# Folding a layer's output weights with pairs of fp16 numbers, and laying them out later

## Chip, cores and metric

One core of a Trainium2 chip runs the whole program. The metric is the device time of one execution in microseconds (us), from the first to the last instruction with what lies around them. A profile of one execution shows what each engine did: PE (TensorE), ACT (ScalarE), DVE (VectorE), POOL (GpSimd) and SP (SyncE, here a queue of transfers only).

## What is computed

Two images of 128 x 128 points with 96 channels. The first layer, after a group normalisation, is an attention over channels:

```python
qkv = conv1x1(x, w_qkv) + b_qkv
qkv = depthwise_conv3x3(qkv, w_dw) + b_dw
q, k, v = split(qkv)                      # per head: 24 channels x 16384 points
q, k = q / norm(q), k / norm(k)
attn = softmax((q @ k.T) * temperature)   # 24 x 24 for each head
out = conv1x1(attn @ v, w_out) + b_out
x = x + out
```

A second layer (searching for similar channels in shifted patches, `motif_grams` and `motif_terms`) follows. The change does not touch it.

## The kernel before

Each image goes through `attention`, `motif_grams` and `motif_terms` one after the other; `b` is the image. `prepare` runs once, ahead of the first. In `attention` each engine has its own program, written out by hand in order; semaphores are the only link between them.

**First convolution.** q and k come from one 3x3 convolution with folded weights `wa`, `wb`, `wc`, written in the form that makes two rows of output out of four products (lines 0 to 3 of a transformed input, lines 1 and 2 the inner ones, 0 and 3 the outer ones). The 32 units are four rows each, and a unit has two pairs of rows `n = 2u, 2u + 1`. For each pair PE makes the inner and the outer lines (L981) into one of two PSUM buffers, ACT copies the inner ones to `side` (L868), POOL adds and DVE subtracts them into `td` (L582, L626), DVE adds the outer ones to get `y` (L633), ACT rounds `y` to fp16 (L875, `qk_high`), DVE takes the rest (L640, `qk_low`), and PE multiplies the two into the Gram matrices (`grams`, L988), two pairs later. Beside it, for a unit three ahead, POOL makes the transformed input (`v_terms`, L574), ACT its fp16 high part (`high`, L842) and DVE its low part (`low_part`, L619, tile `low`). In the first image DVE also makes constants in units 2 to 9 (`constants`), at the head of a unit, so behind the last unit's `qk_low`.

**Fold.** v is never computed: its convolution, the attention matrix and the output weights are folded into one 3x3 convolution. From the Gram matrices a short chain gives the 96x96 matrix `mix` (attention times output weights). Before, ACT lays out the v weights in fp32 in the first image, in units 4 to 15 (`lay_out`): `wv_u` has for each of 12 taps the v weights times the tap, padded to 160 columns, `wv_c` the rest and the bias rows. They serve both images. After `mix`, PE multiplies them by it line by line in the order `LINES` = (1, 2, 0, 3) (L1037 to L1047), into the PSUM banks `wide` and `rest`; for each line ACT rounds three pieces into the fp16 weights `wfa`, `wfb`, `wfc` (L924 to L926) and DVE takes two rests (L735, L738). Semaphore `att_act` counts ACT's steps, `wf_split` DVE's.

**Second convolution.** PE runs it over 32 units, again in inner and outer lines (L1057 to L1071); a line is seven products of 96 columns for each of the two row pairs. Each half raises `outs`. ACT waits for 2n+1 of `outs` and takes the inner lines (L932), POOL makes sums, DVE waits for 2n+2 and adds to the image. SP waits for 2m+2 and then loads again the input of unit 12+m (L516). Products of zeros (`add_zeros`) fill PE's waits in the chain before `mix`.

Of the kernel before, what the change touches and what calls it, by code (L numbers as in the profile page):

```python
# [59 lines left out]
WV = C + 64  # L60
V_TERMS = ((0, 2, ALU.subtract), (1, 2, ALU.add), (2, 1, ALU.subtract), (3, 1, ALU.subtract))
# [123 lines left out]
def prepare(nc, k, ins, x, img, att_sems):  # L185
# [4 lines left out]
    with ExitStack() as ctx:  # L190
# [61 lines left out]
        def _(pool):  # L252
# [32 lines left out]
            pool.wait_ge(zeroed, DIAG + 3)  # L285
            for first in (C, C + 3):
                nc.gpsimd.tensor_copy(k["wv_c"][:, :, first:first + 3], v_bias[:].rearrange("p (i v) -> p i v", v=3))
# [122 lines left out]
    + ("rows_ready0", "rows_ready1", "parts_in0", "parts_in1", "parts_in2", "saved0", "saved1", "saved2",  # L410
# [3 lines left out]
def attention(nc, b, k, x, img, shared, v_dram, x1_rows, x1_out, sems):  # L414
# [13 lines left out]
    with ExitStack() as ctx:  # L428
# [21 lines left out]
        mix = sb("mix", [C, C], F32)  # L450
# [11 lines left out]
         att_pe, att_act, wf_split, pivot_in, pivot_out, outs, o_s, o_t, o_a, evac) = (sems[n] for n in ATT_SEMS[:34])  # L462
        rows_ready = [sems[f"rows_ready{j}"] for j in range(2)]
# [139 lines left out]
        def _(dve):  # L603
# [79 lines left out]

            first_terms()
# [46 lines left out]
            dve.sem_inc(att, 1)  # L731
            for r, i in enumerate(LINES):
                taps = slice(3 * i, 3 * i + 3)
                dve.wait_ge(att_act, 3 + 3 * r + 1)
                nc.vector.tensor_tensor(wfb[0:C, taps, :], taps_of(wide[i])[0:C], wfa[0:C, taps, :], ALU.subtract  # L735
                                        ).then_inc(wf_split, 1)
# [96 lines left out]
        def _(act):  # L833
# [43 lines left out]
            def lay_out(t):  # L877

                i, d = divmod(t, 3)
                by = k["taps_v"][:, t:t + 1]  # L880
                for to, of in ((k["wv_u"][:, t, 0:C], slice(0, C)), (k["wv_u"][:, t, C:WV], slice(0, WV - C)),
                               (k["wv_c"][:, i, 32 * d:32 * d + 32], slice(64, C))):
                    nc.scalar.activation(to, k["w_v"][:, of], ACT.Identity, scale=by)
# [11 lines left out]
            for u in range(UNITS):  # L895
# [10 lines left out]
                if b == 0 and 4 <= u < 16:  # L906
                    lay_out(u - 4)
# [12 lines left out]
            nc.scalar.activation(mix[:, :], ps[0][0:C, 1, 0:C], ACT.Copy).then_inc(att_act, 1)  # L920
            for r, i in enumerate(LINES):
                taps = slice(3 * i, 3 * i + 3)
                act.wait_ge(att_pe, 4 + r)
                nc.scalar.activation(wfa[:, taps, :], taps_of(wide[i]), ACT.Copy).then_inc(att_act, 1)  # L924
                nc.scalar.activation(wfb[C:P, taps, :], taps_of(rest[i])[C:P], ACT.Copy).then_inc(att_act, 1)
                nc.scalar.activation(wfc[:, i, :], tail_of(rest[i])[0:XCR], ACT.Copy).then_inc(att_act, 1)  # L926
# [9 lines left out]
        def _(pe):  # L936
# [88 lines left out]
            add_zeros(ps_w[:, 1, :], 15)  # L1025
# [11 lines left out]
            for i in LINES:  # L1037
                for dx in range(3):
                    for bank, first in ((wide[i], 0), (rest[i], 32)):
                        nc.tensor.matmul(bank[:, C * dx:C * dx + C], k["wv_u"][:, 3 * i + dx, first:first + P], mix[:, :],  # L1040
                                         start=True, stop=True)
                centre = i in (1, 2)
                if centre:
                    nc.tensor.matmul(tail_of(rest[i])[0:XCR], k["last_row"][:, i - 1, :], k["b_out"][:, :], start=True,
                                     stop=False)
                nc.tensor.matmul(tail_of(rest[i])[0:XCR], k["wv_c"][:, i, :], mix[:, :], start=not centre, stop=True
                                 ).then_inc(att_pe, 1)  # L1047
# [741 lines left out]
def build(nc, x, w_qkv, b_qkv, w_dw, b_dw, temperature, w_out, b_out, out):  # L1789
# [5 lines left out]
    with ExitStack() as ctx:  # L1795
# [16 lines left out]
            wv_u=sb("wv_u", [C, 12, WV], F32), wv_c=sb("wv_c", [C, 4, XCR], F32),  # L1812
            last_row=sb("last_row", [1, 2, XCR], F32), minus_low=sb("minus_low", [P, 1], F32),
# [41 lines left out]
```

## Time and profile before

| | us |
|---|---|
| median of 3 runs (1470.74 to 1479.9) | 1471.12 |
| the profiled execution | 1469.96 |
| its span, first to last instruction | 1468.2 |
| PE busy in it | 1312.2 (89%) |
| DVE busy | 1142.1 (78%) |
| ACT busy | 886.8 (60%) |
| POOL busy | 654.3 (45%) |

The rows further down come from the same execution. Times count from the start of the span. A line of the timeline gives the start, the duration, the engine, the line of the kernel, the operation, what it writes and reads, how many, and in brackets the idle time before it and who ended it. In the first image the first convolution runs from about 57 to 253 us, the chain to `mix` to 262, the fold to 270, the second convolution to 354.

### The profile page before, as it was taken

How to read it: one execution, taken by the hardware profiler on the slowest of the kernel's cores; microseconds unless marked ns; L12 is line 12 of the kernel's file. 1: busy time of each engine (PE TensorE's matmuls, PEld its weight loads, DVE VectorE, ACT ScalarE, POOL GpSimd, SP SyncE). 2: the span in 40 equal slices, each digit the busy share in tenths (PEclk: the TensorE clock that was granted, in tenths of full speed). 3: DMA queues.
4: the chain of work that ended last, by engine and by line, in shares of the span. 5: the costliest groups of instructions: out<-in, count | busy, mean ns of one | idle time of the engine just before them, and what ended most of it. 6: DMA issues, size and time to landing. Idle time of an engine off the chain costs nothing. (4 is left out here: it accounts for less than half of the span.)

```text
span 1468.2 us, 34011 instructions
## 1 busy us (share of the span) xinstructions
PE 1312.2 (89%) x13586; PEld 1050.8 (72%) x13586; DVE 1142.1 (78%) x1896; ACT 886.8 (60%) x1013; POOL 654.3 (45%) x672
## 2 busy tenths in 40 slices
PE   3889998996999599999979999989959968999998
PEld 1788897996899355555549998979949954555554
DVE  6577777477873699999967777745877838999998
ACT  3566664311553399999955556532135409999996
POOL 4888894242220244434038998814422113344400
PEclk9999999998999699999999999999979978999999
DMA  5466632593225344464427865319405235274533
GB/s 213 125 185 199 204 110 54 155 310 113 88 75 230 114 136 119 140 163 94 121 97 251 253 209 166 89 30 278 107 1 216 109 109 169 77 188 107 149 72 103
DMA packets 75876, 210.27 MB, mean 143 GB/s; under 512 B 15306, under 2 KB 15414, under 8 KB 72646
## 3 DMA queue, kind: packets, MB, share of 16 engines
q1 hardware_dynamic: 61214, 158.10, 34.1%
q0 software_dynamic: 6720, 36.93, 9.5%
q10 hardware_dynamic: 7784, 13.07, 3.3%
q8 instruction: 107, 1.75, 0.5%
q14 instruction: 51, 0.42, 0.1%
HBM read 91.54 MB, written 67.04 MB: 108 GB/s over the span
## 5 line engine op out<-in xcount | busy, mean ns | idle before, releaser
L1780 PE MATMUL acc<-rnd,ident 128*128 128x376 f32 x1152 | 391.9, 484 | 13.6 <-ACT rnd L1757 13.6
L1780 PEld LDWEIGHTS acc<-rnd,ident 128*128 128x128 f32 x1152 | 216.9, 192 | 134.0 <-ACT rnd L1757 15.0
L956 PE MATMUL ps_a<-wa,shared 128*128 128x192 f16 x1536 | 296.7, 247 | 9.3 <-DMA xc<-low 7.4
L956 PE MATMUL ps_a<-wb,xb 128*128 128x192 f16 x1536 | 295.5, 246 | 0.0
L1752 ACT ACTIVATE rnd_m<-prod,plus_round,scale 128x1504 f32<-128x1504 f32 x144 | 235.7, 1637 | 40.3 <-DVE prod L1603 30.3
L1716 DVE SCALAR_TENSOR_TENSOR over<-prod,scale,rnd 128x1504 bf16<-128x1504 f32 x144 | 256.4, 1783 | 0.0
L574 POOL TENSOR_TENSOR vt<-z 96x256 f32<-96x256 f32 x248 | 253.2, 1041 | 3.6 <-ACT z L850 3.5
L1757 ACT ACTIVATE rnd<-rnd_m,minus_round 128x1504 f32<-128x1504 f32 x144 | 223.2, 1550 | 4.7
L1660 POOL DMA_INDIRECT near<-f_planes,index x42 | 120.4, 2866 | 148.5 <-DVE prod L1603 142.4
L956 PEld LDWEIGHTS ps_a<-wa,shared 128*128 128x128 f16 x1536 | 150.6, 98 | 12.3 <-DMA xc<-low 8.5
L956 PE MATMUL ps_a<-wfa,shared 128*128 128x96 f16 x1536 | 155.7, 206 | 3.2 <-issue 2.8
L956 PE MATMUL ps_a<-wfb,xb 128*128 128x96 f16 x1536 | 155.6, 205 | 0.0
L956 PEld LDWEIGHTS ps_a<-wb,xb 128*128 128x128 f16 x1536 | 150.6, 98 | 0.1
L956 PEld LDWEIGHTS ps_a<-wfa,shared 128*128 128x128 f16 x1536 | 139.4, 98 | 1.8 <-issue 1.8
L956 PEld LDWEIGHTS ps_a<-wfb,xb 128*128 128x128 f16 x1536 | 137.2, 98 | 2.4 <-issue 2.4
L1603 DVE TENSOR_TENSOR prod<-shared,near 128x1504 f32<-128x1504 f32 x72 | 123.8, 1719 | 15.0 <-DMA near<-near 7.9
L1603 DVE TENSOR_TENSOR prod<-shared,img 128x1504 f32<-128x1504 f32 x72 | 124.2, 1726 | 8.1 <-DMA img<-near 7.9
L582 POOL TENSOR_TENSOR td<-side 128x192 f32<-128x192 f32 x128 | 98.7, 771 | 66.7 <-ACT side L868 66.7
L956 PE MATMUL ps_a<-wc,xc 102*128 102x192 f16 x512 | 127.2, 248 | 0.0
L875 ACT ACTIVATE qk<-y_s 128x384 f16<-128x384 f32 x128 | 66.9, 523 | 97.6 <-DVE y_s L633 97.6
L1784 PE MATMUL acc<-over,minus_ident 128*128 128x376 bf16 x576 | 117.0, 326 | 9.6 <-DVE over L1716 9.6
L640 DVE TENSOR_TENSOR qk<-y_s,qk 128x384 f16<-128x384 f32 x128 | 88.5, 691 | 44.5 <-ACT qk L875 44.5
(344 smaller groups left out, 2450.7 us busy)
## 6 DMA issues: line engine op xcount, KB each, us to landing
xb<-shared ACTq DMA_DIRECT2D x64, 195.0 KB, 2.7
f_planes<-img SPq DMA_DIRECT2D x8, 1536.0 KB, 14.1
shared<-f_planes SPq DMA_DIRECT2D x16, 768.0 KB, 5.8
v_a<-shared SPq DMA_DIRECT2D x40, 260.0 KB, 2.7
v_b<-xb SPq DMA_DIRECT2D x40, 260.0 KB, 3.1
shared<-v_a SPq DMA_DIRECT2D x40, 260.0 KB, 4.8
xb<-v_b SPq DMA_DIRECT2D x40, 260.0 KB, 5.5
v_c<-xc SPq DMA_DIRECT2D x40, 195.0 KB, 3.3
```

The lines of the kernel that those rows point to most:

```text
L574: last = nc.gpsimd.tensor_tensor(out[:, i], row(p_), row(q_), op)
L582: nc.gpsimd.tensor_tensor(td[:, n % 2, 0], side[:, n % 2, 0], side[:, n % 2, 1], ALU.add).then_inc(t_made, 1)
L640: nc.vector.tensor_tensor(qk[:, n % 4, :, C2:2 * C2], y[:, n % 2], qk[:, n % 4, :, 0:C2], ALU.subtract).then_inc(qk_lo, 1)
L875: nc.scalar.activation(qk[:, n % 4, :, 0:C2], y[:, n % 2], ACT.Copy).then_inc(qk_hi, 1)
L956: mm = lambda a, w, first, end: nc.tensor.matmul(out(i), a, w, start=first, stop=end)
L1603: return vec.tensor_tensor(prod[:, n % PRODS], fv, nv, ALU.mult)
L1660: pool.indirect_dma_start((near2 if second else near)[:, s, cells], None, f_dram.rearrange("y (e o) -> (y e) o", o=1), bass.IndirectOffset ...
L1716: nc.vector.scalar_tensor_tensor(over[:, n % 2], prod[:, n % PRODS], scale[:, sh:sh + 1], rnd[:, n % RNDS], ALU.mult, ALU.is_lt).then_inc( ...
L1752: nc.scalar.activation(rnd_m[:, n % 2], prod[:, n % PRODS], ACT.Identity, bias=k["plus_round"][:, 0:1], scale=scale[:, sh:sh + 1]).then_in ...
L1757: nc.scalar.activation(rnd[:, n % RNDS], rnd_m[:, n % 2], ACT.Identity, bias=k["minus_round"][:, 0:1]).then_inc(rnd_done, 1)
L1780: nc.tensor.matmul(o(m), k["ident"][:, :], rnd[:, n % RNDS, BR * m:BR * m + BR, :], start=False, stop=False, skip_group_check=True)
L1784: last = nc.tensor.matmul(o(m), k["minus_ident"][:, :], over[:, n % 2, BR * m:BR * m + BR, :], start=False, stop=(sh == KK - 1), skip_grou ...
```

## The change

The laid-out weights become pairs of fp16 numbers, high and low, in the same bytes, and so do `mix` (times 64) and the output bias. A folded product is high x high + high x low + low x high, three fp16 products in place of one fp32 product. Laying out moves from units 4 to 15 to units 22 to 30 and is divided: DVE multiplies a line's weights by its taps into `v_w` (end of units 22, 24, 26, 28), ACT rounds them (end of units 23, 25, 27, 29), DVE takes the low parts (end of units 24, 26, 28, 30). After `mix` PE folds lines 1 and 2, then runs the inner lines of unit 0, folds lines 0 and 3, runs the inner lines of unit 1, and then the outer lines of units 0 and 1. ACT and DVE scale by 1/64 as they take the folded weights. `prepare` makes both parts of the bias rows on POOL.

```diff
@@ prepare, POOL
             for first in (C, C + 3):
-                nc.gpsimd.tensor_copy(k["wv_c"][:, :, first:first + 3], v_bias[:].rearrange("p (i v) -> p i v", v=3))
+                last = nc.gpsimd.tensor_copy(k["wv_c"][:, 0, :, first:first + 3], v_const)
+            last.then_inc(zeroed, 1)
+            pool.wait_ge(zeroed, DIAG + 4)
+            for first in (C, C + 3):
+                nc.gpsimd.tensor_tensor(k["wv_c"][:, 1, :, first:first + 3], v_const,
+                                        k["wv_c"][:, 0, :, first:first + 3], ALU.subtract)
@@ attention, pieces of a line i
+        LAY_FROM = 22
+        def laid_parts(i):
+            u_ = [k["wv_u"][:, s, 3 * i:3 * i + 3, :] for s in range(2)]
+            c_ = [k["wv_c"][:, s, i, 0:C].rearrange("p (d c) -> p d c", d=3) for s in range(2)]
+            return (([t[:, :, 0:C] for t in u_], v_w[:]), ([t[:, :, C:WV] for t in u_], v_w[:, :, 0:WV - C]),
+                    (c_, v_w[:, :, WV - C:C]))
@@ attention, DVE
+            def lay_product(i):
+                nc.vector.tensor_tensor(v_w[:], k["w_v"][:, 0:C].unsqueeze(1).to_broadcast([C, 3, C]),
+                                        k["taps_v"][:, 3 * i:3 * i + 3].unsqueeze(2).to_broadcast([C, 3, C]), ALU.mult
+                                        ).then_inc(v_product, 1)
+            def lay_low(i):
+                dve.wait_ge(laid, i + 1)
...
+                for to, of in laid_parts(i):
+                    last = nc.vector.tensor_tensor(to[1], of, to[0], ALU.subtract)
+                c.then_wait(last)
...
                 qk_low(2 * u + 1)
+                if b == 0 and LAY_FROM < u <= LAY_FROM + 8 and u % 2 == 0:
+                    lay_low((u - LAY_FROM) // 2 - 1)
+                if b == 0 and LAY_FROM <= u < LAY_FROM + 8 and u % 2 == 0:
+                    lay_product((u - LAY_FROM) // 2)
...
+            dve.wait_ge(att_act, 3)
+            nc.vector.scalar_tensor_tensor(mix[:, 1, :], ps[0][0:C, 1, 0:C], MSCALE, mix[:, 0, :], ALU.mult,
+                                           ALU.subtract).then_inc(mix_lo, 1)
...
                 dve.wait_ge(att_act, 3 + 3 * r + 3)
-                nc.vector.scalar_tensor_tensor(wfc[C:XCR, i, :], wfc[C:XCR, i, :], k["minus_low"][C:XCR, 0:1],
-                                               tail_of(rest[i])[C:XCR], ALU.mult, ALU.add).then_inc(wf_split, 1)
+                c.then_wait(nc.vector.tensor_scalar(wfc[C:XCR, i, :], wfc[C:XCR, i, :], k["minus_low"][C:XCR, 0:1],
+                                                    None, ALU.mult))
+                nc.vector.scalar_tensor_tensor(wfc[C:XCR, i, :], tail_of(rest[i])[C:XCR], 1.0 / MSCALE,
+                                               wfc[C:XCR, i, :], ALU.mult, ALU.add).then_inc(wf_split, 1)
@@ attention, ACT
-            def lay_out(t):
...
+            def lay_out(i):
...
+                act.wait_ge(v_product, i + 1)
+                for to, of in laid_parts(i):
+                    last = nc.scalar.activation(to[0], of, ACT.Copy)
+                last.then_inc(laid, 1)
...
-                if b == 0 and 4 <= u < 16:
-                    lay_out(u - 4)
+                if b == 0 and LAY_FROM < u <= LAY_FROM + 8 and u % 2 == 1:
+                    lay_out((u - LAY_FROM) // 2)
@@ attention, PE
-            add_zeros(ps_w[:, 1, :], 15)
+            add_zeros(ps_w[:, 1, :], 12)
...
             pe.wait_ge(att_act, 3)
-            for i in LINES:
+            pe.wait_ge(mix_lo, 1)
+            def fold(i):
+                terms = ((0, 0), (0, 1), (1, 0))
...
-            for lines in (INNER, OUTER):
+            def unit(n, lines, ready=None):
                 for j in range(2):
-                    last = conv(at(0, j), ORDER[0], slot_out[0], j, lines, wfa, wfb, wfc,
-                                ready=weights_in if j == 0 else None)
-                last.then_inc(outs, 1)
-            for n in range(1, UNITS):
+                    last = conv(at(n, j), ORDER[n], slot_out[n], j, lines, wfa, wfb, wfc,
+                                ready=ready if j == 0 else None)
+                return last
+            fold(1)
+            fold(2)
+            unit(0, INNER, weights_in).then_inc(outs, 1)
+            fold(0)
+            fold(3)
+            unit(1, INNER)
+            unit(0, OUTER, weights_in).then_inc(outs, 2)
+            unit(1, OUTER).then_inc(outs, 1)
+            for n in range(2, UNITS):
```

## Rows read from the trace of the kernel before

**Rows 1.** Span and mean granted clock of the core.
```profile
core 0: 1468.2 us, clock 0.964
```

**Rows 2.** Windows, second convolution, first image: length, busy by engine, PEclk, DMA, GB/s.
```profile
270.00:354.00 84.00, 78.76 (x1796) 77.68 (x1793) 53.96 (x195) 16.75 (x35) 35.53 (x62) 1.00 0.79 234
```

**Rows 3.** Timeline of the fold, first image, with SP's first two reloads.
```profile
262.34 0.25 ACT L920 ACTIVATE mix<-ps_a 96x96 f32<-96x96 f32 x1 [1.34 <-PE ps_a L1033]
262.64 1.58 PE L1040 MATMUL ps_a<-mix,wv_u 96*128 96x96 f32 x12 [0.33 <-ACT mix L920]
...
264.95 0.41 ACT L924 ACTIVATE wfa<-ps_a 128x288 f16<-128x288 f32 x1 [2.36 <-PE ps_a L1046]
...
265.39 0.45 DVE L735 TENSOR_TENSOR wfb<-ps_a,wfa 96x288 f16<-96x288 f32 x1 [3.77 <-ACT wfa L924]
...
265.81 0.25 ACT L926 ACTIVATE wfc<-ps_a 102x96 f16<-102x96 f32 x1
266.09 0.32 DVE L738 SCALAR_TENSOR_TENSOR wfc<-wfc,minus_low,ps_a 6x96 f16<-6x96 f16 x1 [0.25 <-ACT wfc L926]
...
269.82 0.21 PE L956 MATMUL ps_a<-wfa,shared 128*128 128x96 f16 x1
...
271.03 0.21 PE L956 MATMUL ps_a<-wfa,shared 128*128 128x96 f16 x1
...
272.73 0.33 SPq L519 DMA_DIRECT2D shared<-v_a  x1
...
275.14 0.32 SPq L519 DMA_DIRECT2D shared<-v_a  x1
```

**Rows 4.** Timeline, end of the first convolution, first image: DVE, ACT and PE's wait.
```profile
246.85 0.56 DVE L633 TENSOR_TENSOR y_s<-ps_a,td 128x384 f32<-128x384 f32 x1
247.44 0.52 ACT L875 ACTIVATE qk<-y_s 128x384 f16<-128x384 f32 x1 [1.50 <-DVE y_s L633]
247.87 0.47 ACT L868 ACTIVATE side<-ps_a 128x384 f32<-128x384 f32 x1
248.00 0.56 DVE L640 TENSOR_TENSOR qk<-y_s,qk 128x384 f16<-128x384 f32 x1 [0.59 <-ACT qk L875]
248.47 0.75 DVE L626 TENSOR_TENSOR td<-side 128x192 f32<-128x192 f32 x1
...
253.42 0.54 PE L988 MATMUL ps_g<-qk 128*96 128x192 f16 x4 [1.88 <-DVE qk L640]
```

**Rows 5.** One line's instructions: duration in ns (least, median, most), first and last start.
```profile
L883 ACT ACTIVATE wv_u<-w_v,taps_v x24: 331/347/360, 84.4 to 156.5; 96x96 f32<-96x96 f32 x12, 96x64 f32<-96x64 f32 x12
```

**Rows 6.** Timeline of DVE, first image: starts of `low`, one each unit, and a constant.
```profile
90.01 1.27 DVE L619 SCALAR_TENSOR_TENSOR low<-vt,mom_t,shared 96x1024 f16<-96x1024 f32 x1
...
92.33 1.11 DVE L664 TENSOR_SCALAR own_block<-iota,plane_f 128x9 f32<-128x9 f32 x2
...
97.47 1.27 DVE L619 SCALAR_TENSOR_TENSOR low<-vt,mom_t,shared 96x1024 f16<-96x1024 f32 x1
...
119.00 1.27 DVE L619 SCALAR_TENSOR_TENSOR low<-vt,mom_t,shared 96x1024 f16<-96x1024 f32 x1
...
125.11 1.27 DVE L619 SCALAR_TENSOR_TENSOR low<-vt,mom_t,shared 96x1024 f16<-96x1024 f32 x1
```

**Rows 7.** Timeline of DVE, units 25 and 29, first image: single instructions.
```profile
215.56 0.56 DVE L633 TENSOR_TENSOR y_s<-ps_a,td 128x384 f32<-128x384 f32 x1 [0.54 <-DVE td L626]
...
219.91 1.07 DVE L640 TENSOR_TENSOR qk<-y_s,qk 128x384 f16<-128x384 f32 x1
...
239.25 0.34 DVE L626 TENSOR_TENSOR td<-side 128x192 f32<-128x192 f32 x1
```

**Rows 8.** Timeline of PE, second convolution, first image: its longest stop.
```profile
333.04 0.20 PE L956 MATMUL ps_a<-wfa,shared 128*128 128x96 f16 x1 [2.11 <-issue]
```

**Rows 9.** Windows at the end of the first convolution, first image; columns as in Rows 2.
```profile
250.00:254.00 4.00, 1.73 (x17) 1.24 (x15) 2.34 (x4) 1.27 (x3) 0.59 (x1) 0.98 0.00 0
254.00:256.00 2.00, 2.00 (x9) 1.13 (x8) 0.01 (x1) 0.49 (x1) 0.00 (x0) 0.50 0.03 8
```

More of the change, by code:

```diff
@@ L60 @@
 WV = C + 64
+MSCALE = 64.0
 V_TERMS = ((0, 2, ALU.subtract), (1, 2, ALU.add), (2, 1, ALU.subtract), (3, 1, ALU.subtract))
@@ L449, in attention @@
         probs = sb("probs", [HH, 2, C], F32)
-        mix = sb("mix", [C, C], F32)
+        mix = sb("mix", [C, 2, C], F16)
+        v_w = sb("v_w", [C, 3, C], F32)
         dev_w = (y[:].rearrange("p s r o -> p (s r o)")[:, 0:20 * GN]
@@ L734, in _ @@
                 dve.wait_ge(att_act, 3 + 3 * r + 1)
[L735 to L736 removed]
+                nc.vector.scalar_tensor_tensor(wfb[0:C, taps, :], taps_of(wide[i])[0:C], 1.0 / MSCALE,
+                                               wfa[0:C, taps, :], ALU.mult, ALU.subtract).then_inc(wf_split, 1)
                 dve.wait_ge(att_act, 3 + 3 * r + 3)
[L738 to L739 removed]
+                c.then_wait(nc.vector.tensor_scalar(wfc[C:XCR, i, :], wfc[C:XCR, i, :], k["minus_low"][C:XCR, 0:1],
+                                                    None, ALU.mult))
+                nc.vector.scalar_tensor_tensor(wfc[C:XCR, i, :], tail_of(rest[i])[C:XCR], 1.0 / MSCALE,
+                                               wfc[C:XCR, i, :], ALU.mult, ALU.add).then_inc(wf_split, 1)
             def outer_rows(n):
@@ L875, in qk_high @@
                 nc.scalar.activation(qk[:, n % 4, :, 0:C2], y[:, n % 2], ACT.Copy).then_inc(qk_hi, 1)
-            def lay_out(t):
[L879 to L883, printed above, removed]
+            def lay_out(i):
+                if i == 0:
+                    nc.scalar.activation(k["b_split"][:, 0, :], k["b_out"][:, :], ACT.Copy, scale=MSCALE)
+                act.wait_ge(v_product, i + 1)
+                for to, of in laid_parts(i):
+                    last = nc.scalar.activation(to[0], of, ACT.Copy)
+                last.then_inc(laid, 1)
             act.wait_ge(turned, 1)
@@ L919, in _ @@
             act.wait_ge(att_pe, 3)
-            nc.scalar.activation(mix[:, :], ps[0][0:C, 1, 0:C], ACT.Copy).then_inc(att_act, 1)
+            nc.scalar.activation(mix[:, 0, :], ps[0][0:C, 1, 0:C], ACT.Copy, scale=MSCALE).then_inc(att_act, 1)
             for r, i in enumerate(LINES):
@@ L923, in _ @@
                 act.wait_ge(att_pe, 4 + r)
-                nc.scalar.activation(wfa[:, taps, :], taps_of(wide[i]), ACT.Copy).then_inc(att_act, 1)
-                nc.scalar.activation(wfb[C:P, taps, :], taps_of(rest[i])[C:P], ACT.Copy).then_inc(att_act, 1)
-                nc.scalar.activation(wfc[:, i, :], tail_of(rest[i])[0:XCR], ACT.Copy).then_inc(att_act, 1)
+                nc.scalar.activation(wfa[:, taps, :], taps_of(wide[i]), ACT.Copy, scale=1.0 / MSCALE).then_inc(att_act, 1)
+                nc.scalar.activation(wfb[C:P, taps, :], taps_of(rest[i])[C:P], ACT.Copy, scale=1.0 / MSCALE
+                                     ).then_inc(att_act, 1)
+                nc.scalar.activation(wfc[:, i, :], tail_of(rest[i])[0:XCR], ACT.Copy, scale=1.0 / MSCALE
+                                     ).then_inc(att_act, 1)
             for n in range(UNITS):
@@ L1036, in _ @@
             pe.wait_ge(att_act, 3)
-            for i in LINES:
+            pe.wait_ge(mix_lo, 1)
+            def fold(i):
+                terms = ((0, 0), (0, 1), (1, 0))
                 for dx in range(3):
                     for bank, first in ((wide[i], 0), (rest[i], 32)):
-                        nc.tensor.matmul(bank[:, C * dx:C * dx + C], k["wv_u"][:, 3 * i + dx, first:first + P], mix[:, :],
-                                         start=True, stop=True)
+                        for w_, m_ in terms:
+                            nc.tensor.matmul(bank[:, C * dx:C * dx + C], k["wv_u"][:, w_, 3 * i + dx, first:first + P],
+                                             mix[:, m_, :], start=(w_ == 0 and m_ == 0), stop=(w_ == 1))
                 centre = i in (1, 2)
                 if centre:
[L1044 to L1047, printed above, removed]
+                    for m_ in range(2):
+                        nc.tensor.matmul(tail_of(rest[i])[0:XCR], k["last_row"][:, i - 1, :], k["b_split"][:, m_, :],
+                                         start=(m_ == 0), stop=False)
+                for w_, m_ in terms:
+                    last = nc.tensor.matmul(tail_of(rest[i])[0:XCR], k["wv_c"][:, w_, i, :], mix[:, m_, :],
+                                            start=(not centre and w_ == 0 and m_ == 0), stop=(w_ == 1))
+                last.then_inc(att_pe, 1)
             def at(n, j):
```

11 lines of the change are left out of this document (8 added, 3 removed).

## Prediction

> **What bounds the kernel now.** I began with span and clock [rows 1]: one core, and the profiled execution (1469.96 us, span 1468.2) stands for the runs, whose median of 1471.12 lies 2.9 us above that span; I add differences to the median. Then the windows by stage [rows 2]: the second convolution of the first image keeps PE busy for 78.8 of 84 us, at the full clock. What starts that convolution earlier moves nearly everything after it, because the next stage waits for its statistics. The same stages come once more, for the second image.
>
> Third, the timeline of the fold [rows 3]. The reader is to see a chain: ACT copies `mix` at 262.34, PE folds four lines from 262.64 on, ACT rounds each line with three instructions (264.95 to 266.06 for the first), DVE subtracts, and only when all four folds are issued does PE reach its first convolution product at 269.82. The fold is 7.18 us of PE time in a row. Last, the end of the first convolution [rows 4]. There PE is not the limit: DVE runs `y_s`, waits 0.59 us for ACT's rounding of it, runs `qk`, and goes straight on to the next `td`. At the very end PE stands still for 1.88 us until DVE's `qk` comes. So every piece of DVE work put into this tail is on the path, and so is ACT work that goes ahead of `side`.
>
> **Laying out, moved to units 22 to 30 (first image only).** Removed: 36 small ACT instructions in units 4 to 15 [rows 5]. I price that at nothing: a unit that holds three of them still takes 6.11 us, from one `low` to the next (119.00 to 125.11) [rows 6], no longer than the rest. POOL, PE and DVE cover them. If that cover is wrong, the gain is at most 0.7 us in all.
>
> Added on DVE, at the end of even units: a 96x288 product, and a unit or two later three subtractions 288, 192 and 96 wide. A 288-wide one takes 0.45 us [rows 3], a 384-wide one 0.56 and starts its successor after 0.47 [rows 4]; so I take 0.4 for the product and 0.36 + 0.26 + 0.25 + 0.05 for wait = 0.9 for the three. That is 0.4 us in unit 22, 1.3 in each of 24, 26 and 28, 0.9 in unit 30. Behind them in DVE's queue stand `td` and `y_s` of the next pair of rows; for these wait ACT's rounding, then `side`, POOL's half of `td`, and PE, which needs the bank free.
>
> The trace holds this very situation. In unit 6 the kernel puts its constants in the same place, two of them 1.11 us together, with a small one ahead 1.27 [rows 6]. That unit lasts from 90.01 to 97.47, 7.46 us: 1.35 more than 6.11. So DVE work there is paid in full, not hidden. The units 22 to 26 have up to 0.54 us of DVE idle time before `y_s` in some rounds [rows 7], so I take 0.2 for unit 22 and 1.0 each for 24 and 26 (bounds 0.1 to 0.4 and 0.5 to 1.4). In the tail nothing covers them: 1.3 for unit 28 (0.8 to 1.3). In unit 30 a delayed `td` may find POOL idle and shrink from 0.75 us [rows 4] towards the 0.34 it takes elsewhere [rows 7]: 0.7 (0.4 to 0.9).
>
> In the tail the ACT part counts too. It stands behind the rounding of an odd unit and ahead of the next `side`, which now follows the rounding at once (247.44, 247.87), and DVE's `td` at 248.47 waits for that `side` [rows 4]. Three copies 288, 192 and 96 wide take 0.41 (a 288-wide one) + about 0.33 + 0.25 (a 96-wide one) [rows 3], about 0.9 with their overlap. In units 23, 25 and 27 POOL or DVE is later anyway: nothing. In unit 29: 0.8 (0.4 to 0.9). Sum of this part: 0.2 + 1.0 + 1.0 + 1.3 + 0.8 + 0.7 = 5.0 us later (2.6 to 6.3), once.
>
> One more row bears on it: `qk` on DVE takes 1.07 us in unit 25, where POOL makes its terms beside it, and 0.56 in the tail [rows 4, 7]. The Trainium skill, page "SBUF — State Buffer", section "Who interferes with whom", says that a VectorE instruction with two SBUF inputs contends with a GpSimd instruction that reads SBUF, and that the first to start holds the port to its end; the trace agrees (1.07 against 0.56). By that rule the new product and subtractions of units 22 to 26 would push POOL's terms as well, and these units would cost the full 3.0 instead of 2.2, a sum of 5.8.
>
> **The fold itself (both images).** Each fp32 product becomes three of fp16, but an fp32 one is two PE instructions: 12 in 1.58 us for six products [rows 3]. Fp16 products with 96 columns go at 1.21 us for 28 (269.82 to 271.03), 0.0432 each. A centre line has 18 + 2 + 3 = 23 of them, 0.99 us; an outer one 21, 0.91. Four lines take 3.8 instead of 7.18. But only the first line is on the path as PE work; after it ACT and DVE are.
>
> Step by step from `mix` (262.34): ACT done 262.59; the new wait for the low half adds one DVE instruction, 0.3, so PE starts at 262.97. Line 1 has been folded by 263.96, plus 0.2 for the last product to land; ACT rounds it 264.17 to 265.28 (1.11 as now); DVE then has a scaling, about 0.17, a wait and the add of 0.32 [rows 3], where it had the add alone: ready at 265.87. PE meanwhile folded line 2 and stands idle 0.9. Line 2 is rounded by 266.4 and ready at 267.0; PE idles again 0.8. Inner products of unit 0 end at 267.9. Folds of lines 0 and 3 end at 268.8 and 269.7, the inner products of unit 1 at 270.9. ACT rounds line 0 from 269.05 and line 3 to 271.28; with DVE line 3 is ready at 271.87, so PE idles 0.7 in unit 0's outer products, which end at 272.8, and unit 1's at 274.0. Now: unit 1's end shows as SP's second issue at 275.14 [rows 3], which follows the last product's start by about the 0.2 of one product: 274.95. So 1.0 us earlier per image (0.3 to 1.6), 2.0 for both.
>
> What is moved with it: SP's first reload waits for unit 0's two halves, 272.73 now, then about 272.95, as the inner half of unit 1 goes ahead. It is needed twelve units later, so 0.2 us costs nothing; the second reload comes 1.0 earlier. ACT's `side` of units 0 and 1 goes behind the rounding of lines 0 and 3, as now. The three zero products taken out before the fold hide behind DVE's sums: nothing. POOL's four small instructions more in the preparation come while it has time in hand before the weights' rounding: nothing.
>
> **A term without a size.** In the second convolution PE stops now and then between two products with no releaser, at worst for 2.11 us [rows 8]. About 28 more products per image change where such stops fall: between 2 us less and 2 us more, taken as 0.
>
> **Sum.** +5.0 - 2.0 + 0 + 0 = +3.0 us: 1471.1 + 3.0 = 1474.1. My bounds for the three terms together: 2.6 - 0.7 - 3.2 - 2 = -3.3, and 6.3 - 0.6 + 2 = +7.7.
>
> **Rivals.**
> 1. The moved laying out fits into DVE's idle time, as the 0.59 us waits suggest (two in each unit). Against it: the order on DVE is fixed and the new work stands after `qk`, not in those waits; and unit 6 paid in full. Then -2.0 alone: 1469.1. Chance 0.22.
> 2. All that PE saves per image, 7.18 - 3.8 - 0.3 for the low half = 3.1 us, reaches the end. Against it: ACT's 1.11 us per line. 5.0 - 6.2 = -1.2: 1469.9. Chance 0.06.
> 3. The fold gains nothing, because the waits for the low half and for DVE's extra step eat it: +5.0, 1476.1. Chance 0.08.
> 4. The slower side by a mechanism of its own: PE's three idle stretches in the fold bring its granted clock from full to half. At the end of the first convolution it fell: 0.98 in 250 to 254, 0.50 in 254 to 256, with PE busy only 1.73 of the 4 us before [rows 9]. In the new fold PE would be busy for 2.3 of the 4 us from 263 to 267: more, but not by much. If it falls at about 267 and six us pass at half the clock, 3 us are lost per image: 1471.1 + 3.0 + 6.0 = 1480.1. It decides only if it falls. The Trainium skill, page "TensorE: Matmul & The Clock Gate", section "What's actually happening", says that the throttled state is the default and activity releases it; the trace agrees in the 0.50 after the idle tail. Chance 0.12.
>
> My forecast has 0.52.
>
> **Numbers.** The likeliest is 1474, its own range 1471 to 1478. Rivals 1 and 2 lie below, so the range starts at 1468; it ends at 1479, the upper bound of the sum, and leaves out about 0.13. One per cent, 14.7 us, is about what a measurement here can tell from no change. Even a fold that cost nothing in both images saves only 14.4 us, so faster by that much is nearly excluded: 0.01. Slower by so much needs the clock to fall in the tail, in the fold and for longer than the trace shows: 0.03. Within 1%: 0.96.
>
> **What would show it.** Right: `low` of units 24 to 28 over a us late in the first image and not in the second; `side` late behind the copies of unit 29; PE's wait for the last `qk` longer; the second reload about 1 us earlier after `mix` in both images. Wrong: units 22 to 30 as long as now, a first product waiting on something other than ACT and DVE, or a granted clock of 0.5 between `mix` and the first reload.

## The result, and the profile after

The changed kernel takes 1481.68 us in the median of 20 runs, the kernel before 1472.55 in 20 runs beside it: ratio 1.0065, interval 1.0045 to 1.0084, some 9.6 us more. The forecast was 3.0 more, and the range ended 8 above the median of before; the result lies beyond it. The profiled execution is one of the slower: 1486.7 us, with this span and clock [rows 1]:

```profile
core 0: 1485.0 us, clock 0.959
```

I follow the time through three stretches that can be marked in both traces: from the `low` of unit 22 to ACT's copy of the sums (`gram`), from `mix` to the `side` of unit 2 in the second convolution (the third `side`), and from there to the last `side`. Before, in the first and the second image: 54.18 and 54.36, 14.02 and 14.02, 75.90 and 72.27 us. After: **62.77** and 54.56, **15.63** and **13.65**, 78.83 and 72.33. The marks of the first image, before (its `mix` stands in [rows 3]) and then after (its `low` and `mix` stand further down):

```profile
200.14 1.27 DVE L619 SCALAR_TENSOR_TENSOR low<-vt,mom_t,shared 96x1024 f16<-96x1024 f32 x1
254.32 0.49 ACT L910 ACTIVATE gram<-ps_g 96x384 f32<-96x384 f32 x1 [1.54 <-PE ps_g L1016]
276.36 0.49 ACT L932 ACTIVATE side<-ps_a 128x384 f32<-128x384 f32 x1 [1.92 <-PE ps_a L956]
```

```profile
262.45 0.49 ACT L953 ACTIVATE gram<-ps_g 96x384 f32<-96x384 f32 x1 [1.88 <-PE ps_g L1061]
286.12 0.49 ACT L977 ACTIVATE side<-ps_a 128x384 f32<-128x384 f32 x1 [1.93 <-PE ps_a L1001]
```

So the end of the first convolution takes 8.6 us more, in the first image only. DVE's timeline shows where; it answers [rows 6, 7]:

```profile
199.68 1.28 DVE L636 SCALAR_TENSOR_TENSOR low<-vt,mom_t,shared 96x1024 f16<-96x1024 f32 x1
...
201.88 0.84 DVE L703 TENSOR_TENSOR v_w<-w_v,taps_v 96x288 f32<-96x288 f32 x1
...
206.68 1.27 DVE L636 SCALAR_TENSOR_TENSOR low<-vt,mom_t,shared 96x1024 f16<-96x1024 f32 x1
...
212.91 1.27 DVE L636 SCALAR_TENSOR_TENSOR low<-vt,mom_t,shared 96x1024 f16<-96x1024 f32 x1
...
215.11 0.64 DVE L711 SCALAR_TENSOR_TENSOR b_split<-b_out_s,b_split 1x96 f16<-1x96 f32 x1
215.67 0.71 DVE L714 TENSOR_TENSOR wv_u<-v_w,wv_u 96x288 f16<-96x288 f32 x2
216.31 0.24 DVE L714 TENSOR_TENSOR wv_c<-v_w,wv_c 96x96 f16<-96x96 f32 x1
216.58 0.87 DVE L703 TENSOR_TENSOR v_w<-w_v,taps_v 96x288 f32<-96x288 f32 x1
217.38 0.87 DVE L643 TENSOR_TENSOR td<-side 128x192 f32<-128x192 f32 x1
...
221.42 1.27 DVE L636 SCALAR_TENSOR_TENSOR low<-vt,mom_t,shared 96x1024 f16<-96x1024 f32 x1
...
229.72 1.11 DVE L714 TENSOR_TENSOR wv_u<-v_w,wv_u 96x288 f16<-96x288 f32 x2
230.75 0.78 DVE L714 TENSOR_TENSOR wv_c<-v_w,wv_c 96x96 f16<-96x96 f32 x1
231.56 0.86 DVE L703 TENSOR_TENSOR v_w<-w_v,taps_v 96x288 f32<-96x288 f32 x1
...
244.03 0.71 DVE L714 TENSOR_TENSOR wv_u<-v_w,wv_u 96x288 f16<-96x288 f32 x2
244.67 0.24 DVE L714 TENSOR_TENSOR wv_c<-v_w,wv_c 96x96 f16<-96x96 f32 x1
244.95 0.45 DVE L703 TENSOR_TENSOR v_w<-w_v,taps_v 96x288 f32<-96x288 f32 x1
```

The reader is to see the same instruction at two prices. The product takes 0.84 to 0.87 us in units 22, 24 and 26, and 0.45 in unit 28; the small subtraction 0.24 or 0.78; the pair of wide ones 0.71 or 1.11. From one `low` to the next unit 22 lasts 7.00 us (6.11 before), unit 24 8.51 (6.23 before). POOL's timeline for the same times:

```profile
209.64 1.41 POOL L591 TENSOR_TENSOR vt<-z 96x256 f32<-96x256 f32 x2
...
214.73 0.90 POOL L599 TENSOR_TENSOR td<-side 128x192 f32<-128x192 f32 x1
215.60 2.44 POOL L591 TENSOR_TENSOR vt<-z 96x256 f32<-96x256 f32 x2
...
229.34 0.90 POOL L599 TENSOR_TENSOR td<-side 128x192 f32<-128x192 f32 x1
...
230.47 1.64 POOL L591 TENSOR_TENSOR vt<-z 96x256 f32<-96x256 f32 x2
...
243.07 0.63 POOL L599 TENSOR_TENSOR td<-side 128x192 f32<-128x192 f32 x1 [1.66 <-ACT side L910]
247.28 0.59 POOL L599 TENSOR_TENSOR td<-side 128x192 f32<-128x192 f32 x1 [3.58 <-ACT side L910]
```

POOL runs beside the dear ones and rests between 243.70 and 247.28, beside the cheap ones. The dear ones end just behind an instruction of POOL's: `b_split` at 215.75, 0.12 us after `td` (215.63); the product at 232.42, 0.31 us after the last `vt` (232.11). In one group POOL waits instead: the subtractions at 215.67 are cheap though POOL runs, and its two `vt` beside them and the product take 2.44 us, where two take 1.41 at 209.64.

Second, the fold. Its timeline in the first image answers [rows 3]:

```profile
270.49 0.25 ACT L963 ACTIVATE mix<-ps_a 96x96 f16<-96x96 f32 x1 [1.34 <-PE ps_a L1078]
270.76 0.25 DVE L770 SCALAR_TENSOR_TENSOR mix<-ps_a,mix 96x96 f16<-96x96 f32 x1 [1.00 <-ACT mix L963]
271.16 0.93 PE L1090 MATMUL ps_a<-mix,wv_u 96*128 96x96 f16 x18 [0.71 <-DVE mix L770]
...
272.62 0.41 ACT L967 ACTIVATE wfa<-ps_a 128x288 f16<-128x288 f32 x1 [1.88 <-PE ps_a L1098]
...
274.04 0.26 DVE L780 SCALAR_TENSOR_TENSOR wfc<-ps_a,wfc 6x96 f16<-6x96 f32 x1
...
274.45 0.24 PE L1001 MATMUL ps_a<-wfa,shared 128*128 128x96 f16 x1 [0.35 <-DVE wfc L780]
...
279.55 0.41 ACT L967 ACTIVATE wfa<-ps_a 128x288 f16<-128x288 f32 x1 [4.30 <-PE ps_a L1098]
...
283.69 0.33 SPq L536 DMA_DIRECT2D shared<-v_a  x1
...
285.07 0.37 SPq L536 DMA_DIRECT2D shared<-v_a  x1
```

PE reaches its first convolution product 3.96 us after `mix` starts, where it took 7.48 before. But then ACT, which has to round lines 0 and 3, stands idle for 4.30 us, because PE folds line 0 only behind unit 0's inner products. The second reload comes 14.58 us after `mix` (12.80 before). And the granted clock falls; windows of 2 us from `mix`, columns as in [rows 2], first image:

```profile
270.49:272.49 2.00, 1.33 (x25) 1.23 (x26) 0.25 (x1) 0.24 (x1) 0.00 (x0) 1.00 0.03 8
272.49:274.49 2.00, 1.65 (x26) 1.35 (x24) 0.96 (x3) 1.42 (x4) 0.00 (x0) 0.68 0.00 0
274.49:276.49 2.00, 1.20 (x14) 1.01 (x15) 0.96 (x3) 0.71 (x3) 0.00 (x0) 0.50 0.00 0
276.49:278.49 2.00, 2.00 (x28) 2.00 (x26) 0.00 (x0) 0.00 (x0) 0.00 (x0) 0.50 0.00 0
278.49:280.49 2.00, 2.00 (x33) 2.00 (x31) 0.45 (x1) 0.89 (x3) 0.00 (x0) 0.61 0.03 8
```

From the shares 0.68 and 0.61 PE runs at 1.2 GHz from about 273.2 to 280.05, 6.8 us. In the second image it stays at 2.4 GHz, though PE is no busier:

```profile
992.45:994.45 2.00, 1.32 (x25) 1.22 (x26) 0.25 (x1) 0.25 (x1) 0.00 (x0) 1.00 0.00 0
994.45:996.45 2.00, 1.38 (x26) 1.16 (x24) 1.11 (x4) 1.66 (x5) 0.00 (x0) 1.00 0.03 8
```

The 2.9 us more in the first image's second convolution are told of in the last section. The two profiled executions lie 16.7 us apart: the first two stretches hold 9.8 of them and the third 3.0, and the rest lies in the stages between, 1.6 us at most in each.

### The profile page after: what moved, and what is told of

The parts are those of the page before. It is cut to its first block and busy times, and to the rows that moved or that the text cites. A ratio compares the mean times of both kernels' runs of the same rounds, so it can differ in the third digit from the quotient of the medians.

```text
span 1485.0 us, 34123 instructions
## 1 busy us (share of the span) xinstructions
PE 1313.6 (88%) x13636; PEld 1048.7 (71%) x13636; DVE 1147.4 (77%) x1923; ACT 881.8 (59%) x990; POOL 661.0 (45%) x674
## 5 line engine op out<-in xcount | busy, mean ns | idle before, releaser
L591 POOL TENSOR_TENSOR vt<-z 96x256 f32<-96x256 f32 x248 | 258.4, 1062 | 4.2 <-ACT z L892 4.0
L1847 PEld LDWEIGHTS acc<-over,minus_ident 128*128 128x128 bf16 x576 | 47.9, 98 | 104.3 <-DVE over L1779 74.1
```

The source lines that it names most:

```text
L591: last = nc.gpsimd.tensor_tensor(out[:, i], row(p_), row(q_), op)
L1847: last = nc.tensor.matmul(o(m), k["minus_ident"][:, :], over[:, n % 2, BR * m:BR * m + BR, :], start=False, stop=(sh == KK - 1), skip_grou ...
```

## Experiments

The two costs, laying out and fold, are first taken apart, then each is followed to its cause. The table at the end of this section has the stretches and ratios of all kernels.

**1. The changed kernel without laying out.** The laid weights are zeros, set once by POOL at the start; the fold computes with them.

```diff
+            nc.gpsimd.memset(k["wv_u"][:], 0.0)
+            nc.gpsimd.memset(k["wv_c"][:], 0.0)
+            nc.gpsimd.memset(k["b_split"][:], 0.0)
-                if b == 0 and LAY_FROM < u <= LAY_FROM + 8 and u % 2 == 0:
-                    lay_low((u - LAY_FROM) // 2 - 1)
-                if b == 0 and LAY_FROM <= u < LAY_FROM + 8 and u % 2 == 0:
-                    lay_product((u - LAY_FROM) // 2)
-                if b == 0 and LAY_FROM < u <= LAY_FROM + 8 and u % 2 == 1:
-                    lay_out((u - LAY_FROM) // 2)
```

> The changed kernel with nothing laid out in units 22 to 30; zeros that POOL writes in its idle time at the start stand for the laid-out weights, so the first layer's output lacks the attention. If the laying out is the loss (theory 1), the first convolution of the first image ends as in the kernel before: from `low` of unit 22 to the Gram matrices' copy 54.2 us instead of 62.8, and the whole is about 8.5 us faster than the changed kernel, near the kernel before within 3 us. If the loss is in the fold's order and PE's clock, or in the second convolution behind it (theory 2), the stretch shortens but most of the 9 us stays and the time is 1478 or more.

Measured: 1472.93 us, ratio 1.0024 (0.9995 to 1.0052). Unit 22 to the copy takes 54.06, so the 8.6 us are the laying out's. From `mix` to the third `side` 15.71 and 15.70, with the clock at 0.50 in both images: the fold alone costs 3.4 us.

**2. The kernel before with the laying out added** at the same places, into memory that nobody reads; its own fp32 laying out stays.

```diff
+                if b == 0 and LAY_FROM < u <= LAY_FROM + 8 and u % 2 == 0:
+                    lay_low((u - LAY_FROM) // 2 - 1)
+                if b == 0 and LAY_FROM <= u < LAY_FROM + 8 and u % 2 == 0:
+                    lay_product((u - LAY_FROM) // 2)
...
+                if b == 0 and LAY_FROM < u <= LAY_FROM + 8 and u % 2 == 1:
+                    lay_high((u - LAY_FROM) // 2)
```

> The kernel before, with the laying out of the changed kernel added in units 22 to 30 into spare tiles that nothing reads; fold and order as before. Theory 1: 7 to 9 us slower than the kernel before, all of it between `low` of unit 22 and the copy of the Gram matrices in the first image, with the product on DVE at 0.85 us in units 22 to 26 and 0.45 in unit 28. Theory 2: within 3 us of the kernel before. My prediction's own price for this part was 5.0 us.

Measured: 1480.53, ratio 1.0087 (1.0059 to 1.0116). Unit 22 to the copy 62.76; the fold 14.02 in both images, at the full clock. The laying out costs 8.6 us by itself, twice shown. The clock in the fold is another matter: in the profiled executions it falls without the laying out (experiment 1) and stays full with it here, where the fold is the old one.

**3. The laying out ten units earlier.**

```diff
-        LAY_FROM = 22
+        LAY_FROM = 12
```

> The changed kernel with the laying out ten units earlier, in units 12 to 20, where POOL makes its terms throughout. If POOL's hold on the port is what doubles the work on DVE, each even unit costs about 2.1 us (8 to 9 us in all, as in units 24 and 26) and the end of the convolution costs nothing more: about as slow as the changed kernel. If instead the loss is that nothing covers the work in the tail, the early units cover it and the first convolution is 3 us longer at most than before, so the whole 5 us faster than the changed kernel.

Measured: 1480.85, ratio 1.0071 (1.0044 to 1.0099). Units 22 on are as before (54.11), but the ten units ahead of them take 71.31 us from `low` to `low`, where they take 62.81 in the kernel before and 63.39 in the changed one: 7.9 to 8.5 us paid there. It is the work on DVE that is paid for, not the place at the end. The prices are again those beside POOL or without it: in unit 16 the small subtraction takes 0.77 us beside POOL's `vt`, and the product behind it, with POOL at rest, 0.46.

**4. Zeros in the fold's waits.** Fourteen more products of zeros on PE: 3 before the wait for `mix`, 4 each in the waits for lines 1 and 2, 3 for line 3.

```diff
+            add_zeros(ps_w[:, 1, :], 3)
             pe.wait_ge(att_act, 3)
...
+                if r != 2:
+                    add_zeros(ps_w[:, 1 if r < 2 else 0, :], 4 if r < 2 else 3)
```

> The changed kernel with fourteen more products of zeros on PE, put where PE waits in the fold: 3 while the mix is rounded, 4 each before the waits for line 1 and for line 2 in unit 0's inner products, 3 before the wait for line 3. The zeros go to PSUM nobody reads then. Theory A (PE's clock falls in the fold because PE stands idle there; zeros keep it up): the granted clock stays 1.00 from the mix to 14 us behind it in both images, and the time from the mix to the third side of the second convolution is 13.6 to 13.9 us in both, where the changed kernel had 15.6 in the image in which its clock fell; laying out still costs 8.6, so 1470.2 + 8.6 - 0.5 = about 1478. Theory B (the clock falls for another reason, and zeros only add work): the clock still falls to 0.50 in at least one image, and the time from the mix is 15.6 or more there, about 1481.

Measured: 13.64 us from `mix` to the third `side` in both images, at the full clock. The window that fell to 0.50 in the changed kernel, here:

```profile
274.19:276.19 2.00, 1.86 (x30) 1.37 (x31) 0.81 (x3) 0.47 (x2) 0.00 (x0) 1.00 0.00 0
```

In the trace theory A holds. The median, 1481.21, is no lower than the changed kernel's, yet the interval of the ratio (1.0044 to 1.0107) holds what the stretches give (1.0053). Two microseconds cannot be seen in the totals of ten runs; here only the trace decides, and it is of the fastest of the ten (1476.08).

**5. The order of before with the new fold**: all four lines folded in a row, then unit 0 whole, then unit 1.

```diff
-            fold(1)
-            fold(2)
+            for i in LINES:
+                fold(i)
             unit(0, INNER, weights_in).then_inc(outs, 1)
-            fold(0)
-            fold(3)
-            unit(1, INNER)
-            unit(0, OUTER, weights_in).then_inc(outs, 2)
-            unit(1, OUTER).then_inc(outs, 1)
-            for n in range(2, UNITS):
+            unit(0, OUTER, weights_in).then_inc(outs, 1)
+            for n in range(1, UNITS):
```

> The changed kernel, but PE folds all four lines first and then runs unit 0's inner and outer products, as in the kernel before; pairs of fp16 and the laying out stay. In the changed kernel ACT stands idle 2.7 us (second image) to 4.3 us (first) before it can round line 0, since PE puts the inner products ahead of that fold. If ACT's four roundings are the chain, folding first makes unit 2 begin 1.5 to 2.5 us earlier after `mix` than in the changed kernel, in each image: 3 to 5 us less in all, with the clock at full. If the fold's PE time is the chain, as the change has it, the old order costs up to 1 us per image.

Measured: 1479.13, ratio 1.0052 (1.0026 to 1.0079). 14.32 us in the first image, where the clock fell, and 12.08 in the second, where it did not: 1.3 to 1.6 less than the changed kernel with the same clock. The order that the change brings costs time.

**6. The three zeros given back** that the change took out ahead of the sums.

```diff
-            add_zeros(ps_w[:, 1, :], 12)
+            add_zeros(ps_w[:, 1, :], 15)
```

> The changed kernel with the fifteen products of zeros before the sums of the attention, as in the kernel before, instead of twelve; nothing else differs. Theory A (the three zeros that the change took out are what lets PE's clock fall in the fold): clock 1.00 and 13.65 us from the mix to the third side in both images, about 1479. Theory B (PE's idle time inside the new fold lets it fall, whatever stands before): the clock falls in one or both images as in the changed kernel, 15.6 us there, about 1481.

Measured: 1483.05, ratio 1.0087 (1.0055 to 1.0119); the clock fell in both images (15.63 and 15.77). Theory A fell: what stands before the sums is not what lets the clock fall. This window follows the `mix` of the second image by two us; the one behind it is at 0.50:

```profile
988.68:990.68 2.00, 1.39 (x26) 1.16 (x24) 1.11 (x4) 1.65 (x5) 0.00 (x0) 0.84 0.03 8
```

**7. All four lines first, then as in the change** (unit 1's inner products ahead of unit 0's outer ones).

```diff
-            fold(1)
-            fold(2)
+            for i in LINES:
+                fold(i)
             unit(0, INNER, weights_in).then_inc(outs, 1)
-            fold(0)
-            fold(3)
             unit(1, INNER)
```

> The changed kernel, but PE folds all four lines in a row before unit 0's inner products; unit 1's inner products still go ahead of unit 0's outer ones. ACT then has no reason to wait for the fold of line 0 (4.30 us of waiting in the first image of the changed kernel). Theory A (the order, with two folds behind unit 0's inner products, is what makes ACT late): from the mix to the third side 12.1 us or less where the clock stays full, 1.5 less than the changed kernel's 13.65, and about 14.3 where it falls; about 1478 to 1479. Theory B (ACT's wait is hidden behind PE's products anyway): 13.6 as now, about 1481.

Measured: 1476.86, ratio 1.0038 (1.0000 to 1.0076). 11.24 us where the clock stayed full, 14.40 where it fell. Against the changed kernel's 13.65 at the full clock the order alone is worth 2.4 us in an image, more than theory A had; against experiment 5, the inner products of unit 1 give 0.8 of it.

**8. This order, and three zeros while `mix` is rounded**; the laying out stays. The first measurement of experiment 9 was made before this one; the 2.8 us of the expectation come from it.

```diff
+            add_zeros(ps_w[:, 1, :], 3)
             pe.wait_ge(att_act, 3)
             pe.wait_ge(mix_lo, 1)
```

> The changed kernel with its laying out as it is (8.6 us), but the fold ordered otherwise: all four lines first, then the inner products of units 0 and 1, then their outer ones, and 3 more products of zeros on PE while the mix is rounded. Theory A (laying out and fold are independent, and the ordered fold is worth 2.8 us in each image): clock 1.00 behind the mix and 11.2 us from the mix to the third side in both images, unit 22 to the copy of the sums 62.75 as in the changed kernel; 1470.5 + 8.6 - 5.6 = 1473.5, about 8 less than the changed kernel. Theory B (three zeros do not keep the clock; the kernel with another laying out was lucky or helped by its other work on DVE): the clock falls in at least one image and the time there is 14.3, about 1477.

Measured: 1474.75, ratio 1.0028 (0.9997 to 1.0059); 11.23 and 11.24 us at the full clock in both images, in a profiled execution (1466.01) that was the fastest of its ten. The fold is worth 2.8 us in each. ACT now goes from line to line; its timeline in the first image, the first instruction of each line:

```profile
272.46 0.41 ACT L967 ACTIVATE wfa<-ps_a 128x288 f16<-128x288 f32 x1 [1.88 <-PE ps_a L1099]
...
273.71 0.41 ACT L967 ACTIVATE wfa<-ps_w 128x288 f16<-128x288 f32 x1
...
274.72 0.40 ACT L967 ACTIVATE wfa<-ps_a 128x288 f16<-128x288 f32 x1
...
275.72 0.40 ACT L967 ACTIVATE wfa<-ps_w 128x288 f16<-128x288 f32 x1
```

**9. A version made from these runs, measured twice.** The fold of experiment 8. The fp32 products by ACT in units 4 to 15 as before, into memory idle there; their high parts by ACT in units 28 to 31; their low parts by DVE while it waits for the copy of the sums and for the first fold.

```diff
+                if b == 0 and u >= UNITS - 4:
+                    lay_high(u - (UNITS - 4))
-                if b == 0 and LAY_FROM < u <= LAY_FROM + 8 and u % 2 == 1:
-                    lay_out((u - LAY_FROM) // 2)
+                if b == 0 and 4 <= u < 16:
+                    lay_out(u - 4)
...
+            if b == 0:
+                for r in range(3):
+                    lay_low(r)
             dve.wait_ge(gram_out, 1)
```

> A version made from what the runs before showed. Laying out: the fp32 products by ACT in units 4 to 15, as in the kernel before, now into memory that is idle there; their fp16 high parts by ACT in units 28 to 31; their low parts by DVE while it waits for the copy of the sums and for the first fold. Fold: fp16 pairs as in the changed kernel, but all four lines first, then the inner products of units 0 and 1, then their outer ones, with 3 zeros more while the mix is rounded. Theory A (the changed kernel's loss is DVE's laying out beside POOL, 8.6 us, and the order of the fold): unit 22 to the copy of the sums takes 54 to 56 us in the first image as in the kernel before (62.8 in the changed one), the mix to the third side 11.5 to 12.1 in both images (14.0 in the kernel before), about 1466, 4 less than before and 15 less than the changed kernel. Theory B (any laying out behind the first convolution costs as much, and the fold's saving is lost to its waits): unit 22 to the copy 60 or more, about 1475 or slower.

> The same kernel as in the run of the other laying out and ordered fold, measured once more beside the kernel before, because the first measurement left open whether it is faster. Theory A: its stages save 2.8 us twice and cost 0.5, so a ratio near 0.9965, with an interval that lies below 1 or touches it; 11.2 us from the mix to the third side in both images again. Theory B (what the fold saves is given back in the second convolution): a ratio of 1.000, with the third side to the last side longer by 2 us or more than in the kernel before.

Measured: 1466.33, ratio 0.9981 (0.9953 to 1.0008), and again 1465.30, ratio 0.9961 (0.9936 to 0.9986). Unit 22 to the copy 54.67 and 54.01, the fold 11.19 to 11.24 in all four images. It is faster than the kernel before by the second measurement, left open by the first, and by way of the kernel before 0.8 to 1.0% faster than the changed one. The laying out is all but free there: the first stretch is at most 0.5 us longer than in the kernel before, the fold no longer than in experiment 8. Its DVE instructions are the cheap ones, with POOL at rest:

```profile
251.91 0.24 DVE L714 SCALAR_TENSOR_TENSOR b_split<-b_out_s,b_split 1x96 f16<-1x96 f32 x1
252.08 0.64 DVE L719 TENSOR_TENSOR wv_u<-wfa,wv_u 96x480 f16<-96x480 f32 x1
252.65 0.24 DVE L720 TENSOR_TENSOR wv_c<-wfa,wv_c 96x96 f16<-96x96 f32 x1
```

**The stretches together.** Unit 22 to the copy in the first image (for experiment 3 the sum counts the ten units ahead as well), `mix` to the third `side` in both images (* where the clock fell), the sum of their differences to the kernel before, that sum as a ratio of 1471 us, and the measured ratio:

| kernel | laying out | fold, image 1 | fold, image 2 | sum | by the sum | measured |
|---|---|---|---|---|---|---|
| before | 54.18 | 14.02 | 14.02 | | | |
| changed | 62.77 | 15.63* | 13.65 | +9.8 | 1.0067 | 1.0065 |
| 1 not laid out | 54.06 | 15.71* | 15.70* | +3.3 | 1.0022 | 1.0024 |
| 2 before, laid out | 62.76 | 14.02 | 14.02 | +8.6 | 1.0058 | 1.0087 |
| 3 laid out earlier | 54.11 | 15.70* | 15.85* | +11.4 to 11.9 | 1.0077 to 1.0081 | 1.0071 |
| 4 zeros in the waits | 62.75 | 13.64 | 13.64 | +7.8 | 1.0053 | 1.0075 |
| 5 order of before | 62.75 | 14.32* | 12.08 | +6.9 | 1.0047 | 1.0052 |
| 6 fifteen zeros | 62.73 | 15.63* | 15.77* | +11.9 | 1.0081 | 1.0087 |
| 7 folds first | 62.74 | 14.40* | 11.24 | +6.2 | 1.0042 | 1.0038 |
| 8 and three zeros | 62.73 | 11.23 | 11.24 | +3.0 | 1.0020 | 1.0028 |
| 9 own version | 54.67 | 11.19 | 11.23 | -5.1 | 0.9965 | 0.9981 |
| 9 again | 54.01 | 11.19 | 11.24 | -5.8 | 0.9961 | 0.9961 |

All but one of the ratios by the sum lie in the measured interval (experiment 2 misses its lower end, 1.0059, by 0.0001). Within what these intervals can tell, the two stretches explain the change.

## Why the prediction was wrong

**The terms of the sum.** I had +5.0 for the laying out and -2.0 for the fold. The runs show +8.6, and +1.2 in the profiled execution (+1.6 and -0.4).

**Laying out: the mechanism was right, the term mis-sized.** It is paid in full, in the first image alone, and ACT's copies of unit 29 hold `side` back, as I had said:

```profile
249.14 0.68 ACT L925 ACTIVATE wv_u<-v_w 96x288 f16<-96x288 f32 x2
249.73 0.27 ACT L925 ACTIVATE wv_c<-v_w 96x96 f16<-96x96 f32 x1
249.90 0.47 ACT L910 ACTIVATE side<-ps_a 128x384 f32<-128x384 f32 x1
...
250.40 0.36 DVE L643 TENSOR_TENSOR td<-side 128x192 f32<-128x192 f32 x1 [0.57 <-ACT side L910]
```

The tail from unit 28 on costs 3.35 (20.48 after, 17.13 before); I had 2.8. Units 22 to 27 cost 5.24; I had 2.2. There the step fell that took DVE's durations from rows where POOL rests. In units 22, 24 and 26 DVE's added stretches last 0.76, 2.27 and 2.63 us, together 5.66 instead of my 3.0. Of what was missing, 1.15 are the three products (0.38 more each, start to start), 0.94 the subtractions of unit 26, and 0.56 the `b_split` instruction, which I forgot: one row of 96 numbers, 0.64 us long. Nearly all of it, 5.24, reached the next `low`, where I had let 0.8 of 3.0 be hidden.

The row that tells this was in my hands: `qk`, two operands from SBUF, takes 1.07 beside POOL and 0.56 without [rows 4, 7]. I used it for POOL's side and not for the new instructions, which all have two such operands. [rows 6] told it too: two constants of nine columns each took 1.11 us beside POOL, where a subtraction of 96 columns takes 0.24 with POOL at rest. I read the row as work that is paid in full, which it was, and did not ask why so little work took so long. That POOL's work is the cause rests on durations and ends (`b_split` 0.64 and 0.24, the product 0.86 and 0.45, the small subtraction 0.78 and 0.24, the same instruction in two places; the dear ones end 0.12 to 0.31 us behind POOL's); no run took POOL's work away.

The Trainium skill, page "SBUF — State Buffer", section "Who interferes with whom", whose sum I had set at 5.8 without taking it, pointed the right way. An instruction that has to wait until POOL's lets go of the port is what 0.78 instead of 0.24 looks like, and POOL's 2.44 instead of 1.41 beside the cheap subtractions is the same the other way round. The measured 8.6 is 2.8 more than that sum: 2.2 in units 22 to 26, because it, too, was made with the undisturbed durations, and 0.6 in the tail.

**What was taken at nothing.** Units 4 to 15 without ACT's small instructions are no shorter: from one `low` to the next they take 78.2 us together, 77.9 before, and the six of them without constants (10 to 15) 6.11 to 6.22 us each. That was right.

**The fold at the full clock.** In the second image my steps can be laid beside the trace, in us after `mix`: PE's first product 0.63 forecast, 0.68 found; ACT at line 1 1.83 and 2.13; line 1 ready 3.53, and PE's first convolution product 3.97; line 2 4.66 and 5.22; ACT at line 0 6.71 and 7.23; line 3 9.53 and 10.14. So each step came, the waits where I had put them, but 23 products last 1.2 instead of 0.99 us, and small differences add up to 0.6 of the 1.0 us. What is left, 0.37, is the gain. The second reload, by which I wanted to see it, shows it not: 13.38 after `mix` (12.81 before), since SP's first reload now comes late and the second queues behind it.

What I did not see is that the order is poor. ACT stands idle for 2.73 us before line 0 in this image:

```profile
999.68 0.41 ACT L967 ACTIVATE wfa<-ps_a 128x288 f16<-128x288 f32 x1 [2.73 <-PE ps_a L1098]
```

I had named ACT as the limit and then walked through the change's order without asking what ACT's shortest chain would be. With all lines folded first, ACT goes on without a stop, and the saving is 2.8 us (experiment 8). Rival 2 put 3.1 us within reach and spoke of ACT's 1.11 us per line against it; it had the better size, but for another order.

**The clock: rival 4 happened.** I gave it 0.12. Its place was right (PE's waits in the fold) and its length (6.8 us, I had 6), it came 2.7 us after `mix` where I had 4.7, and its price was lower: 15.63 against 13.65, 2.0 us in an image instead of 3.0 (3.2 in the order of experiment 7). Its condition was too coarse. I compared busy times: in the second image PE is busy for 2.70 of the 4 us behind `mix` in the changed kernel, where the clock stayed, and for 2.71 in experiment 6, where it fell. In the profiled executions it fell in 9 of 12 images with the new fold and no zeros in the wait for `mix`, in none of 4 with the old fold, and in none of 8 with zeros in that wait (experiments 4, 8 and 9). These counts come from one execution of each kernel. The mean granted clock of all executions agrees: 0.956 to 0.958 in the six kernels with the new fold and no such zeros, 0.959 to 0.962 in the four measurements with them; the old fold of experiment 2 has 0.957, so other stretches count in it too. The zeros thus speak for PE's idle time around `mix` as what the fall needs; what decides between two images with the same waits stays open.

**The range.** Its upper end, 1479, was the bound of my sum, and this bound held 1.4 us for a unit that cost 2.28. Rival 4 reached 1480.1 only with two falls and a laying out of 5.0; the time came from a laying out of 8.6 and falls in some images. No case of mine had both.

## What to carry to other kernels

Price a new VectorE instruction by a row of the same place: with two SBUF operands beside a busy GpSimd it took two to three times what it took at rest here (0.86 and 0.45, 0.78 and 0.24 us), and every instruction counts, a one-row one too (0.64). When PE's share of a chain shrinks, ask first which engine's chain remains (here ACT's four roundings) and order PE's work so that this engine never waits. And where a shorter stretch of PE work brings waits, fill them with zeros before believing in the saving: three products here kept 2 to 3 us in an image.

## What the runs showed that I had not expected

**Stops of PE in the second convolution.** From the third to the last `side` of the first image the kernels take from 72.10 us (experiment 8) to 80.89 (experiment 9, again); the same kernel took 76.27 in its other profile. In the second image all lie between 70.7 and 73.3. The long ones have stops that nothing in the trace ends, as in [rows 8]; in the 80.89 six of over 0.5 us, 7.23 together, the longest:

```profile
304.63 0.20 PE L1023 MATMUL ps_a<-wfc,xc 102*128 102x96 f16 x1 [1.99 <-issue]
```

In the 72.10 there is one, of 0.84. DMA's share from 300 to 320 us is 1.06 in the one and 1.04 in the other, so its load alone does not tell them apart. No other stretch that the kernels have in common differs by so much between the profiles (the second layer of the first image comes next, 408.4 to 413.8 us), and a kernel's totals scatter by 6 us and more; how much of that is due to these stops, one profile of each kernel cannot show.

**One program, two clocks.** In the changed kernel PE fell to 1.2 GHz behind the `mix` of the first image and stayed at 2.4 GHz behind that of the second, with the same waits to within 0.1 us from `mix` up to the fall. In the profiled executions of the six kernels with the new fold and no zeros in that wait, it fell in every first image and in three of the six second ones, 2.5 to 4.6 us after `mix`, for 6.8 us each time. What lies ahead of `mix` is not the same in the two images: in the changed kernel the clock was at 1.2 GHz from 10.9 to 4.1 us ahead of it in the first, from 9.3 to 5.9 in the second. So this does not show that chance decides.
